# A recommender's pairwise layer and its MLP on one core: from four chunks of 512 rows to eight of 256, with items of two steps

## The chip, the core and the metric

The kernel runs on 1 of the 8 cores of a Trainium2 chip. A core has the engines PE (TensorE, matrix products, which write to PSUM), DVE (VectorE), ACT (ScalarE), POOL (GpSimd, which issues the gathers here) and SP (SyncE, which issues the plain DMAs). Each works through a program of its own in order, and they wait for each other by semaphores. The metric is device microseconds (us), the median of three runs. The profiled execution is a run of its own.

## The reference

For 2048 rows, 32 embedding rows of 64 numbers are gathered from 32 tables. For each of the 496 pairs of fields (i, j) a value is formed with a 64x64 matrix of that pair. The 496 values and 16 dense inputs go through a three-layer MLP:

```python
e = jnp.stack([tbl_0[ids[:, 0]], ..., tbl_31[ids[:, 31]]], axis=1)      # 2048 x 32 x 64
row, col = np.triu_indices(32, k=1)
p, q = e[:, row], e[:, col]
z = jnp.einsum('bni,oni,bno->bn', p, kernel, q)                          # 2048 x 496
h = jnp.concatenate([z, dense_ctx], axis=1)                              # 2048 x 512
h = jnp.maximum(h @ W_top1 + b_top1, 0.0)                                # 512
h = jnp.maximum(h @ W_top2 + b_top2, 0.0)                                # 256
y = h @ W_top3
```

All arrays are float32.

## The kernel before

The rows are worked off in 4 chunks of 512 (`CHUNK`). Fields are handled in twos: two fields of 64 numbers fill the 128 partitions. For each two, POOL gathers 8 pieces of 128 rows x 64 (L258) into one of 4 `landing` slots, PE transposes four 128x128 blocks into the PSUM tile `x_ps` (`transpose_two`, L267), ACT copies that to `xt` (L379) and, rounded to fp32r, to `x_hi` (L384) (`take_two`), and DVE makes the remainder `x_lo` = `xt` - `x_hi` (`split_two`, L457). The weights K are split into a rounded and a remainder part in the same way (`round_k`, `split_k`), once, in 16 parts of 8 steps.

A chunk has 128 steps (`STEPS`). One step (`contract`, L278) is 3 pairs of matmuls: the two of a pair use the upper and the lower 64 rows of the array, with K's 64x128 weights and 512 columns of data, and write a PSUM bank each. The three pairs add K_hi x_hi, K_lo x_hi and K_hi x_lo. DVE then multiplies the 128x1024 result by the other field's `xt` into `product` (`multiply`, L463). `t_ps` has 3 slots (`T_SLOTS`), so the contraction of step g waits for the product of step g - 3. A unit is two steps. `sum_unit` (L295) adds the products over partitions with a 0/1 matrix `selector`, as four float32 matmuls on four groups of 32 columns. After every second unit PE sums two older units, the newest of which is the unit before the present one. A block of 16 units fills one `z_ps`, which ACT copies out (`take_block`) and SP stores to a scratch in HBM.

The order of all this is fixed by tables that every engine reads: `TWO_AT` says ahead of which unit the transposes, copies and split of a two stand. DVE does `split_two` ahead of the products of that unit. In the first chunk (`FIRST_TWO_AT`) three twos stand ahead of the first step, and K's parts are split between the first four of them (`K_BEFORE_TWO`). K's raw parts are loaded into 4 slots that lie in `xt` (`k_raw`), so later loads on SP wait for a split.

In the last chunk SP loads the MLP's weights and the stored z over K's place once `mlp_steps` steps are done, ACT and DVE split them in pieces (`PIECE_UNITS`), and then the MLP runs in chunks of 512 rows (L323 on).

Of the kernel before, what the change touches and what calls it, by code (L numbers as in the profile page):

```python
# [11 lines left out]
P = 128  # L12
# [4 lines left out]
CHUNK = 512  # L17
CHUNKS = B // CHUNK
TILES = CHUNK // P
M = FIELDS // 2  # L20

# [6 lines left out]
STEPS = []  # L28
for m in range(M):
    if m % 2:  # L30
        STEPS.append(("own", m, m))
    STEPS += [("row", m, k) for k in range(m)]
NS = len(STEPS)
UNITS = NS // 2
BLOCKS = 4 * UNITS * 2 // P
UNITS_PER_BLOCK = UNITS // BLOCKS


def contracted(s):

    kind, m, _ = STEPS[s]
    return (m, m) if kind == "row" else (m - 1, m)


def first_step(m):
    return min(s for s in range(NS) if m in contracted(s))


def last_contraction(m):
    return max(s for s in range(NS) if m in contracted(s))  # L50


def last_factor(m):
    return max(s for s, (kind, n, k) in enumerate(STEPS) if (k == m if kind == "row" else m in (n - 1, n)))


def z_row(s, group, h):
    unit = s // 2
    return P * (unit // UNITS_PER_BLOCK) + 32 * (2 * (s % 2) + group) + 2 * (unit % UNITS_PER_BLOCK) + h
# [3 lines left out]
DENSE_ROWS = [z_row(s, g, 1 - h) for s, (kind, _, _) in enumerate(STEPS) if kind == "own" for g, h in ((0, 1), (1, 0))]  # L63
assert len(DENSE_ROWS) == DENSE


K_PARTS = NS // 8
K_COLS = 8 * P
K_SLOTS = 4
# [3 lines left out]
PRODUCT_SLOTS = 5  # L73
X_SLOTS = 4


TWO_AT = {}
for m in range(M):
    TWO_AT[m] = (0, max(first_step(m) // 2 - 3, 0)) if m > 2 else (-1, 58 + 2 * m)
FIRST_TWO_AT = {m: (0, max(first_step(m) // 2 - (1 if m < 9 else 3), 0)) for m in range(M)}  # L80


K_BEFORE_TWO = {0: 5, 1: 9, 2: 13, 3: 16}

# [12 lines left out]

def build(nc, ids, dense_t, tables, kern, w1, b1, w2, b2, w3, out):
    z_dram = nc.dram_tensor("z_scratch", [CHUNKS, BLOCKS, P, CHUNK], F32, kind="Internal").ap()

    ctx = ExitStack()
    with ctx:
# [11 lines left out]
        ids_sb = [sb(f"ids_sb{h}", [P, TILES, FIELDS], I32) for h in range(2)]  # L114
# [33 lines left out]
        mlp_steps = -(-(2 * (4 * H1 + 4 * H2) + (CHUNKS + 2) * BLOCKS * CHUNK) // (2 * P))  # L148

        t_ps = ctx.enter_context(nc.psum_tensor("t_ps", [P, T_SLOTS, 2, CHUNK], F32))  # L150
        x_ps = ctx.enter_context(nc.psum_tensor("x_ps", [P, CHUNK], F32))
        z_ps = ctx.enter_context(nc.psum_tensor("z_ps", [P, CHUNK], F32))

        ids_loaded = [sem(f"ids_loaded{c}") for c in range(CHUNKS)]
# [10 lines left out]
        k_loaded = [sem(f"k_loaded{s}") for s in range(K_SLOTS)]  # L165
# [7 lines left out]
        z_loaded = [sem(f"z_loaded{c}") for c in range(CHUNKS)]  # L173
# [15 lines left out]
        mlp_pieces += [(z_raw[:, c], z_hi[:, c % 2], z_lo[:, c]) for c in range(1, CHUNKS)]  # L189
        assert len(mlp_pieces) == len(PIECE_UNITS) + CHUNKS - 1  # L190
# [4 lines left out]
        def _(sp):  # L195
            def load_ids(c):
                if c >= 2:

                    sp.wait_ge(transposed, (c - 1) * M)
                rows = ids[c * CHUNK:(c + 1) * CHUNK, :]  # L200
                sp.dma_start(ids_sb[c % 2][:], rows.rearrange("(t p) f -> p t f", p=P)).then_inc(ids_loaded[c], 16)

            def load_k(n):
                if n >= K_SLOTS:
                    sp.wait_ge(k_split_done, n - K_SLOTS + 1)
                sp.dma_start(k_raw[:, n % K_SLOTS, :], kern[n]).then_inc(k_loaded[n % K_SLOTS], 16)

            def finish_block(c, b):
                sp.wait_ge(z_copied, c * BLOCKS + b + 1)
                sp.dma_start(z_dram[c, b], z_stage[:]).then_inc(z_stored, 16)  # L210
                sp.wait_ge(z_stored, (c * BLOCKS + b + 1) * 16)
                for n, row in enumerate(DENSE_ROWS):
                    if row // P == b:
                        sp.dma_start(z_dram[c, b, row % P:row % P + 1, :], dense_t[n:n + 1, c * CHUNK:(c + 1) * CHUNK])\
                          .then_inc(dense_stored, 16)

            def load_z(c):
                sp.wait_ge(dense_stored, 16 * DENSE * (c + 1))
                sp.dma_start(z_raw[:, c], z_dram[c].rearrange("b p n -> p b n")).then_inc(z_loaded[c], 16)

            load_ids(0)
            for n in range(K_PARTS):
                load_k(n)
            load_ids(1)
# [15 lines left out]
            sp.wait_ge(y_made, CHUNKS)  # L240
            sp.dma_start(out.rearrange("(c n) o -> c (n o)", c=CHUNKS), y_sb[0:97:32, :]).then_inc(y_stored, 16)
# [3 lines left out]
        def _(pool):  # L245
# [4 lines left out]
            for c in range(CHUNKS):  # L250
                pool.wait_ge(ids_loaded[c], 16)
# [12 lines left out]
        def _(pe):  # L264
# [289 lines left out]
```

## Time and profile before

| | us |
|---|---|
| median of 3 runs (lowest, highest) | 853.68 (852.64, 854.83) |
| profiled execution, its own time | 852.04 |
| span of the profile | 850.2 |
| PE matmul busy | 761.5 (90%) |
| DVE busy | 677.7 (80%) |
| POOL busy | 496.8 (58%) |
| ACT busy | 131.6 (15%) |

The chain that ended last is 71% PE, 10% POOL, 8% DVE and 8% issue. Matmuls overlap in a pipeline, and the recorded duration of one is longer than the distance to the next, so PE's busy share says that it always has something in flight and not that it could do no more. The steps of the argument are therefore read from start times in the timeline.

### The profile page before, as it was taken

The page shows a single profiled execution, that of the slowest core. Times are in us where ns is not written, and L with a number is a line of the kernel's source. Part 1 is how long each engine was busy: PE and PEld are TensorE (multiplying, and loading weights), DVE is VectorE, ACT ScalarE, POOL GpSimd, SP SyncE. Part 2 cuts the span into 40 slices and gives each one's busy share as a digit, 9 for nine tenths or more (in the row PEclk, how much of TensorE's full clock was granted, in tenths as well). Part 3 has the DMA queues.
Part 4 walks back from the last instruction along what each step waited for, and adds up shares of the span by engine and source line. Part 5 has one row for each costly group of instructions (what it writes and reads, how often), then busy time and mean ns, then how long its engine had stood idle before and what let it go on. Part 6 is the DMA issues. An engine that isn't in the chain of part 4 may idle for free.

```text
span 850.2 us, 13581 instructions
## 1 busy us (share of the span) xinstructions
PE 761.5 (90%) x5680; PEld 410.3 (48%) x5680; DVE 677.7 (80%) x623; ACT 131.6 (15%) x209; POOL 496.8 (58%) x518
## 2 busy tenths in 40 slices
PE   0257999999999999999999999999999999989997
PEld 0134444454545454454554444545444444445885
DVE  3556878888988888899988888989888888996321
ACT  3511110010121110001210101001210000112542
POOL 6777777774677777744777777546777760000000
PEclk9979999999999999999999999999999999999999
DMA  7611111111111111110111111111111134001000
GB/s 244 199 25 27 28 40 27 38 28 27 25 40 27 40 30 40 28 30 16 40 27 27 43 28 41 21 29 24 40 27 40 28 87 175 14 1 58 5 0 1
DMA packets 28821, 36.44 MB, mean 43 GB/s; under 512 B 13396, under 2 KB 13908, under 8 KB 28760
## 3 DMA queue, kind: packets, MB, share of 16 engines
q0 software_dynamic: 16384, 16.81, 9.3%
q1 hardware_dynamic: 12376, 18.76, 6.5%
q8 instruction: 45, 0.74, 0.4%
q14 instruction: 16, 0.13, 0.0%
HBM read 31.33 MB, written 4.33 MB: 42 GB/s over the span
## 4 chain that ended last, share of the span: by engine, by line
PE 71%; POOL 10%; issue 8%; DVE 8%; ACT 3%; DMA 1%; DVEq 0%; ACTq 0%
PE t_ps L291 34%; PE z_ps L302 25%; POOL landing L258 10%; DVE product L469 7%; PE x_ps L274 4%; ACT x_hi L384 2%; PE t_ps L331 2%; PE t_ps L333 2%; PE t_ps L332 2%; PE t_ps L347 1%; PE t_ps L346 1%; PE t_ps L345 1%; ACT xt L379 0%; DVE w_lo L475 0%; DMA landing<-tbl,ids_sb 0%
## 5 line engine op out<-in xcount | busy, mean ns | idle before, releaser
L469 DVE TENSOR_TENSOR product<-t_ps,xt 128x1024 f32<-128x1024 f32 x512 | 593.5, 1217 | 33.8 <-PE t_ps L291 30.1
L258 POOL DMA_INDIRECT landing<-tbl,ids_sb x512 | 496.1, 969 | 201.8 <-issue 152.8
L291 PE MATMUL t_ps<-x_hi,k_split 64*128 64x512 f32 x2048 | 351.8, 421 | 27.0 <-DVE product L469 25.7
L291 PEld LDWEIGHTS t_ps<-x_hi,k_split 64*128 64x128 f32 x2048 | 176.0, 188 | 177.5 <-DVE product L469 142.5
L302 PE MATMUL z_ps<-product,selector 128*32 128x512 f32 x2048 | 246.5, 598 | 1.3 <-DVE product L469 1.2
L291 PE MATMUL t_ps<-x_lo,k_split 64*128 64x512 f32 x1024 | 204.3, 394 | 0.0
L379 ACT ACTIVATE xt<-x_ps 128x512 f32<-128x512 f32 x64 | 38.3, 598 | 613.1 <-PE x_ps L274 613.1
L302 PEld LDWEIGHTS z_ps<-product,selector 128*32 128x32 f32 x2048 | 53.4, 109 | 125.1 <-issue 83.7
L291 PEld LDWEIGHTS t_ps<-x_lo,k_split 64*128 64x128 f32 x1024 | 98.2, 187 | 22.2
L460 DVE TENSOR_TENSOR x_lo<-xt,x_hi 128x512 fp32r<-128x512 f32 x64 | 44.4, 694 | 77.2 <-ACT x_hi L384 76.4
L274 PE MATMUL x_ps<-identity,landing 128*128 128x128 f32 x256 | 44.5, 300 | 54.6 <-DMA landing<-tbl,ids_sb 54.6
L274 PEld LDWEIGHTS x_ps<-identity,landing 128*128 128x128 f32 x256 | 28.4, 146 | 95.3 <-issue 53.7
L384 ACT ACTIVATE x_hi<-x_ps 128x512 fp32r<-128x512 f32 x64 | 38.0, 593 | 0.0
L493 DVE TENSOR_TENSOR h_lo<-h_raw,h_hi 128x512 fp32r<-128x512 f32 x16 | 11.1, 691 | 29.6 <-ACT h_hi L427 29.6
L331 PE MATMUL t_ps<-z_hi,w_hi 128*128 128x512 f32 x64 | 25.0, 391 | 0.0
L333 PE MATMUL t_ps<-z_hi,w_lo 128*128 128x512 f32 x64 | 24.9, 389 | 0.0
L332 PE MATMUL t_ps<-z_lo,w_hi 128*128 128x512 f32 x64 | 24.9, 389 | 0.0
L453 DVE TENSOR_TENSOR k_split<-xt,k_split 128x1024 fp32r<-128x1024 f32 x16 | 18.9, 1221 | 6.6 <-ACT k_split L368 6.5
L390 ACT ACTIVATE z_stage<-z_ps 128x512 f32<-128x512 f32 x16 | 9.7, 604 | 59.2 <-PE z_ps L302 59.2
L475 DVE TENSOR_TENSOR z_lo<-z_raw,z_hi 128x2048 fp32r<-128x2048 f32 (+1 forms) x5 | 9.3, 1861 | 10.6 <-ACT z_hi L401 10.6
L368 ACT ACTIVATE k_split<-xt 128x1024 fp32r<-128x1024 f32 x16 | 16.0, 1056 | 4.9 <-DMA xt<-kern 4.9
L425 ACT ACTIVATE h_raw<-t_ps,b_sb 128x512 f32<-128x512 f32 x16 | 11.0, 689 | 18.8 <-PE t_ps L333 18.8
(27 smaller groups left out, 128.9 us busy)
## 6 DMA issues: line engine op xcount, KB each, us to landing
xt<-kern SPq DMA_DIRECT2D x16, 512.0 KB, 4.8
landing<-tbl,ids_sb POOLq DMA_INDIRECT x512, 2.4
z_scratch<-z_stage SPq DMA_DIRECT2D x16, 256.0 KB, 2.0
z_raw<-z_scratch SPq DMA_DIRECT2D x4, 1024.0 KB, 10.3
z_scratch<-dense_t SPq DMA_DIRECT2D x64, 2.0 KB
w_raw<-w SPq DMA_DIRECT2D x1, 1024.0 KB, 5.7
w_raw<-w SPq DMA_DIRECT2D x1, 512.0 KB, 6.9
ids_sb<-ids SPq DMA_DIRECT2D x4, 64.0 KB, 2.2
```

Of the source, the lines that this page charges most:

```text
L258: pool.indirect_dma_start(out=landing[:, n % LANDING, t, a, :], out_offset=None, in_=tables[2 * m + a][:, :], in_offset=bass.IndirectOffse ...
L274: last = pe.transpose(x_ps[:, t * P:(t + 1) * P], landing[:, n % LANDING, t].rearrange("p a d -> p (a d)"), identity[:])
L291: last = pe.matmul(t_ps[:, g % T_SLOTS, half, :], k_split[rows, s, part, :], x[rows, slots[half], :], start=first, stop=final)
L302: last = pe.matmul(z_ps[32 * i:32 * i + 32, :], selector[:, 30 - 2 * r:62 - 2 * r], product[:, g % PRODUCT_SLOTS, i % 2, :], start=(r == 0 ...
L331: pe.matmul(bank, w1_hi[:, k, out_cols], z_hi[:, c % 2, k, :], start=(k == 0), stop=False)
L332: pe.matmul(bank, w1_hi[:, k, out_cols], z_lo[:, c, k, :], start=False, stop=False)
L333: last = pe.matmul(bank, w1_lo[:, k, out_cols], z_hi[:, c % 2, k, :], start=False, stop=(k == BLOCKS - 1))
L379: act.activation(xt[:, m, :], x_ps[:], ACT.Copy)
L384: act.activation(x_hi[:, n % X_SLOTS, :], x_ps[:], ACT.Copy).then_inc(hi_made, 1)
L453: dve.tensor_tensor(k_split[:, 8 * n:8 * n + 8, 1, :], k_raw[:, n % K_SLOTS, :].rearrange("p (s o) -> p s o", o=P), k_split[:, 8 * n:8 * n ...
L460: dve.tensor_tensor(x_lo[:, n % X_SLOTS, :], xt[:, m, :], x_hi[:, n % X_SLOTS, :].bitcast(F32), op=ALU.subtract).then_inc(lo_made, 1)
L469: dve.tensor_tensor(product[:, g % PRODUCT_SLOTS], t_ps[:, g % T_SLOTS], factor, op=ALU.mult)\
```

## The change

The chunk becomes 256 rows, so there are 8, and fields are handled in fours: 4 fields x 2 tiles of 128 rows are again 8 gathers, 4 transposes, two copies of 128x512 and one split of 128x512 (`transpose_four`, `take_four`, `split_four`). What was a step of 512 columns becomes an item of two steps of 256 columns each (`ITEMS`): two steps of neighbouring twos, mostly with the same other field. An item is 6 pairs of matmuls of 256 columns in place of 3 pairs of 512, and one product of 128x1024. A chunk has 64 items. In all there are 512 items as there were 512 steps, and 64 fours as there were 64 twos.

```diff
-CHUNK = 512
+CHUNK = 256
...
+ITEMS = []
+FIRST_ITEM = []
+for q in range(FOURS):
+    FIRST_ITEM.append(len(ITEMS))
+    a, b = 2 * q, 2 * q + 1
+    if q % 2:
+        ITEMS.append((("own", b - 2, None), ("own", b, None)))
+        ITEMS.append((("row", b - 2, a - 2), ("row", b, a)))
+    ITEMS += [(("row", a, k), ("row", b, k)) for k in range(a)]
...
-K_SLOTS = 4
...
-PRODUCT_SLOTS = 5
-X_SLOTS = 4
+PRODUCT_SLOTS = 9
+X_SLOTS = 3
+SUM_EVERY, SUM_AT = 4, 2
+FOUR_AT = (-10, -6, -2, 2, 10, 18, 30, 42)
+FIRST_FOUR_AT = (-1, -1, 3, 7, 14, 22, 30, 42)
...
-K_BEFORE_TWO = {0: 5, 1: 9, 2: 13, 3: 16}
+K_BEFORE_FOUR = (4, 8, 12, 16)
-PIECE_UNITS = (49, 52, 55, 58, 61)
+PIECE_ITEMS = (48, 51, 54, 57, 60)
...
+def units_at(g):
+
+    if g % SUM_EVERY != SUM_AT:
+        return ()
+    return [u for u in ((g - 6) // 2, (g - 4) // 2) if u >= 0]
```

`FOUR_AT` gives the item after which the four of a chunk is transposed (negative numbers lie in the chunk before). Each of its entries leaves 2 when divided by 4, which is where the sums stand. The sums after item g take the units of items g - 6 to g - 3, where those before took the two units ahead of the present one.

```diff
+            def contract(g):
...
+                for half, step in enumerate(ITEMS[j]):
+                    for k, x, first, final in ((k_hi, x_hi, True, False), (k_lo, x_hi, False, False), (k_hi, x_lo, False, True)):
+                        for group, two in enumerate(contracted(step)):
+                            rows = halves[group]
+                            last = pe.matmul(t_ps[:, g % T_SLOTS, group, half, :], k[(2 * j + half) // K_STEPS][rows, (2 * j + half) % K_STEPS, :],
+                                             x[rows, (c * FOURS + two // 2) % X_SLOTS, two % 2, :], start=first, stop=final)
...
+            for g in range(TOTAL):
+                contract(g)
+                for u in units_at(g):
+                    sum_unit(u)
+                for c, q in fours_at(g):
+                    transpose_four(c, q)
...
+            for g in range(-1, TOTAL):
+                if g >= 0:
+                    multiply(g)
+                for c, q in fours_at(g):
+                    while c == 0 and q < len(K_BEFORE_FOUR) and done < K_BEFORE_FOUR[q]:
+                        split_k(done)
+                        done += 1
+                    split_four(c, q)
```

K is kept in 8 pairs of tensors, and each raw part is loaded to where its remainder part will stand, so no load waits for a slot:

```diff
+        for n in range(K_TENSORS):
+            k_hi.append(sb(f"k_hi{n}", [P, K_STEPS, P], F32R, pair_phase))
+            k_phase = ExitStack()
+            k_raw.append(sb(f"k_raw{n}", [P, K_STEPS, P], F32, k_phase))
+            k_phase.close()
+            k_lo.append(sb(f"k_lo{n}", [P, K_STEPS, P], F32R, pair_phase))
...
             def load_k(n):
-                if n >= K_SLOTS:
-                    sp.wait_ge(k_split_done, n - K_SLOTS + 1)
-                sp.dma_start(k_raw[:, n % K_SLOTS, :], kern[n]).then_inc(k_loaded[n % K_SLOTS], 16)
+                sp.dma_start(k_part(k_raw, n),
+                             kern[n].rearrange("p (s o) -> p s o", o=P)).then_inc(k_loaded[n], 16)
```

The ids are loaded in two DMAs instead of four. The MLP, the number of stored blocks (16) and of dense rows keep their work; the stored blocks are put together to 512 rows in HBM, and the MLP's loads start after item 40 of the last chunk's 64.

On PE, between two groups of sums of before (L302 the sums, L291 contraction, L274 the transposes of a two):

```order
L302 MATMUL z_ps<-product,selector 32x512 x8
L291 MATMUL t_ps<-x_hi,k_split 128x512 x4
L291 MATMUL t_ps<-x_lo,k_split 128x512 x2
L291 MATMUL t_ps<-x_hi,k_split 128x512 x4
L291 MATMUL t_ps<-x_lo,k_split 128x512 x2
L274 MATMUL x_ps<-identity,landing 128x128 x4
L291 MATMUL t_ps<-x_hi,k_split 128x512 x4
L291 MATMUL t_ps<-x_lo,k_split 128x512 x2
L291 MATMUL t_ps<-x_hi,k_split 128x512 x4
L291 MATMUL t_ps<-x_lo,k_split 128x512 x2
L302 MATMUL z_ps<-product,selector 32x512 x8
```

On PE in the changed program, around a four (L345 the sums, L316 the transposes, L334 contraction; the rows from L316 on are one item):

```order
L334 MATMUL t_ps<-x_lo,k_hi 128x256 x2
L345 MATMUL z_ps<-product,selector 32x512 x8
L316 MATMUL x_ps<-identity,landing 128x128 x4
L334 MATMUL t_ps<-x_hi,k_hi 128x256 x2
L334 MATMUL t_ps<-x_hi,k_lo 128x256 x2
L334 MATMUL t_ps<-x_lo,k_hi 128x256 x2
L334 MATMUL t_ps<-x_hi,k_hi 128x256 x2
L334 MATMUL t_ps<-x_hi,k_lo 128x256 x2
L334 MATMUL t_ps<-x_lo,k_hi 128x256 x2
```

Transposes that stood either behind the sums or in the middle between two of them now always stand behind the sums, and each pair of matmuls is half as long.

On DVE of before, in the first chunk (L453 a part of K, L460 `x_lo`, L469 products):

```order
L453 TENSOR_TENSOR k_split<-xt,k_split 128x8x128 x4
L460 TENSOR_TENSOR x_lo<-xt,x_hi 128x512
L453 TENSOR_TENSOR k_split<-xt,k_split 128x8x128 x4
L460 TENSOR_TENSOR x_lo<-xt,x_hi 128x512
L469 TENSOR_TENSOR product<-t_ps,xt 128x1024 x2
L453 TENSOR_TENSOR k_split<-xt,k_split 128x8x128 x3
L460 TENSOR_TENSOR x_lo<-xt,x_hi 128x512
L469 TENSOR_TENSOR product<-t_ps,xt 128x1024 x4
```

On DVE of the changed program, at the same place (L489 a part of K, L495 `x_lo`, L518 products):

```order
L489 TENSOR_TENSOR k_lo<-k_raw,k_hi 128x1024 x4
L495 TENSOR_TENSOR x_lo<-xt,x_hi 128x512
L518 TENSOR_TENSOR product<-t_ps,xt 128x1024 x4
L489 TENSOR_TENSOR k_lo<-k_raw,k_hi 128x1024 x4
L495 TENSOR_TENSOR x_lo<-xt,x_hi 128x512
L518 TENSOR_TENSOR product<-t_ps,xt 128x1024 x4
L489 TENSOR_TENSOR k_lo<-k_raw,k_hi 128x1024 x4
L495 TENSOR_TENSOR x_lo<-xt,x_hi 128x512
L518 TENSOR_TENSOR product<-t_ps,xt 128x1024 x7
```

The first products now follow the second four instead of the third two, and the third and fourth group of K's parts stand between products.

## Rows read from the trace of the kernel before

**Rows 1.** The page: busy us, share; granted clock in 40 slices; chain.

```profile
PE 761.5 (90%) x5680; PEld 410.3 (48%) x5680; DVE 677.7 (80%) x623; ACT 131.6 (15%) x209; POOL 496.8 (58%) x518
...
PEclk9979999999999999999999999999999999999999
...
PE 71%; POOL 10%; issue 8%; DVE 8%; ACT 3%; DMA 1%; DVEq 0%; ACTq 0%
```

**Rows 2.** Stretches: length; busy us of PE, PEld, DVE, ACT, POOL; granted clock; DMA.

```profile
42.00:241.00 199.00, 177.07 (x1342) 92.57 (x1342) 162.39 (x149) 22.04 (x40) 141.95 (x148) 0.96 0.13 30
241.00:419.00 178.00, 171.13 (x1348) 87.51 (x1344) 158.23 (x146) 19.47 (x36) 123.00 (x129) 1.00 0.14 31
...
776.00:851.00 75.00, 68.34 (x312) 54.31 (x308) 20.43 (x23) 32.58 (x44) 0.00 (x0) 0.99 0.05 18
```

**Rows 3.** Timeline: start, duration, engine, line, operation, count, idle before.

```profile
448.56 1.92 PE L302 MATMUL z_ps<-product,selector 128*32 128x512 f32 x16
...
450.98 0.40 PE L291 MATMUL t_ps<-x_lo,k_split 64*128 64x512 f32 x2
...
451.43 4.62 DVE L469 TENSOR_TENSOR product<-t_ps,xt 128x1024 f32<-128x1024 f32 x4 [0.42 <-PE t_ps L291]
...
452.37 0.41 PE L291 MATMUL t_ps<-x_lo,k_split 64*128 64x512 f32 x2
...
452.70 0.74 PE L291 MATMUL t_ps<-x_hi,k_split 64*128 64x512 f32 x4
...
453.61 1.92 PE L302 MATMUL z_ps<-product,selector 128*32 128x512 f32 x16
...
455.46 0.66 PE L274 MATMUL x_ps<-identity,landing 128*128 128x128 f32 x4
...
457.27 0.69 DVE L460 TENSOR_TENSOR x_lo<-xt,x_hi 128x512 fp32r<-128x512 f32 x1 [1.23 <-ACT x_hi L384]
...
457.88 4.61 DVE L469 TENSOR_TENSOR product<-t_ps,xt 128x1024 f32<-128x1024 f32 x4
...
459.16 0.72 PE L291 MATMUL t_ps<-x_hi,k_split 64*128 64x512 f32 x4 [0.78 <-DVE product L469]
...
460.05 1.92 PE L302 MATMUL z_ps<-product,selector 128*32 128x512 f32 x16
```

**Rows 4.** Timeline of PE: two groups of sums, transposes in the middle.

```profile
431.45 1.92 PE L302 MATMUL z_ps<-product,selector 128*32 128x512 f32 x16
...
434.89 0.66 PE L274 MATMUL x_ps<-identity,landing 128*128 128x128 f32 x4
...
437.07 1.92 PE L302 MATMUL z_ps<-product,selector 128*32 128x512 f32 x16
```

**Rows 5.** Timeline of PE: a stretch of the MLP.

```profile
778.36 0.39 PE L331 MATMUL t_ps<-z_hi,w_hi 128*128 128x512 f32 x1
778.59 0.39 PE L332 MATMUL t_ps<-z_lo,w_hi 128*128 128x512 f32 x1
```

**Rows 6.** Timeline of PE in the start-up: contraction.

```profile
41.41 1.05 PE L291 MATMUL t_ps<-x_hi,k_split 64*128 64x512 f32 x4
42.26 0.63 PE L291 MATMUL t_ps<-x_lo,k_split 64*128 64x512 f32 x2
```

**Rows 7.** Timeline of PE in the start-up: transposes.

```profile
30.83 1.11 PE L274 MATMUL x_ps<-identity,landing 128*128 128x128 f32 x4 [11.15 <-DMA landing<-tbl,ids_sb]
38.91 1.12 PE L274 MATMUL x_ps<-identity,landing 128*128 128x128 f32 x4 [6.96 <-DMA landing<-tbl,ids_sb]
```

**Rows 8.** Timeline of DVE in the start-up.

```profile
41.91 2.36 DVE L469 TENSOR_TENSOR product<-t_ps,xt 128x1024 f32<-128x1024 f32 x2
44.19 3.48 DVE L453 TENSOR_TENSOR k_split<-xt,k_split 128x1024 fp32r<-128x1024 f32 x3
```

**Rows 9.** The page: the gathers' group; busy, mean ns, idle before.

```profile
L258 POOL DMA_INDIRECT landing<-tbl,ids_sb x512 | 496.1, 969 | 201.8 <-issue 152.8
```

**Rows 10.** Timeline of DVE: the last products.

```profile
772.34 3.47 DVE L469 TENSOR_TENSOR product<-t_ps,xt 128x1024 f32<-128x1024 f32 x3
```

More of the change, by code:

```diff
@@ L20 @@
 M = FIELDS // 2
[L28 to L34, printed above, removed]
+FOURS = M // 2
+WIDE = 512
+WIDES = B // WIDE
+ITEMS = []
[7 more added lines that the diff above has]
+    ITEMS += [(("row", a, k), ("row", b, k)) for k in range(a)]
@@ L35, with contracted @@
+N_ITEMS = len(ITEMS)
+TOTAL = CHUNKS * N_ITEMS
+NS = 2 * N_ITEMS
+UNITS = N_ITEMS // 2
 BLOCKS = 4 * UNITS * 2 // P
 UNITS_PER_BLOCK = UNITS // BLOCKS
-def contracted(s):
-    kind, m, _ = STEPS[s]
+ITEMS_PER_BLOCK = 2 * UNITS_PER_BLOCK
+def contracted(step):
+    kind, m, _ = step
     return (m, m) if kind == "row" else (m - 1, m)
[L45 to L50, printed above, removed]
@@ L53, in last_factor, with factors, last_contraction @@
[L53 to L63, printed above, removed]
+def factors(step):
+    kind, m, k = step
+    return (k, k) if kind == "row" else (m - 1, m)
+def last_contraction(q):
+    return max(j for j, item in enumerate(ITEMS) for step in item for m in contracted(step) if m // 2 == q)
@@ L64, with last_factor, z_place @@
+def last_factor(q):
+    return max(j for j, item in enumerate(ITEMS) for step in item for m in factors(step) if m // 2 == q)
+def z_place(j, half, group, h):
+    unit = j // 2
+    return (2 * (unit // UNITS_PER_BLOCK) + half,
+            32 * (2 * (j % 2) + group) + 2 * (unit % UNITS_PER_BLOCK) + h)
+DENSE_ROWS = [z_place(j, half, g, 1 - h) for j, item in enumerate(ITEMS) for half, (kind, _, _) in enumerate(item)
+              if kind == "own" for g, h in ((0, 1), (1, 0))]
 assert len(DENSE_ROWS) == DENSE
-K_PARTS = NS // 8
+Z_ROWS = 2 * BLOCKS
@@ new lines, with fours_at @@
+X_SLOTS = 3
[4 more added lines that the diff above has]
+PIECE_ITEMS = (48, 51, 54, 57, 60)
+def fours_at(g):
+    return [(c, q) for c in range(CHUNKS) for q in range(FOURS)
+            if g == c * N_ITEMS + FOUR_AT[q] and c or g == FIRST_FOUR_AT[q] and not c]
+def units_at(g):
+    if g % SUM_EVERY != SUM_AT:
+        return ()
+    return [u for u in ((g - 6) // 2, (g - 4) // 2) if u >= 0]
@@ new lines, in finish_block, with load_z @@
+                sp.wait_ge(z_stored, (n + 1) * 16)
+                if part:
+                    for n, (rows, row) in enumerate(DENSE_ROWS):
+                        if rows // 2 == b:
+                            sp.dma_start(z_dram[w, rows, row:row + 1, :], dense_t[n:n + 1, w * WIDE:(w + 1) * WIDE])\
+                              .then_inc(dense_stored, 16)
+            def load_z(w):
+                sp.wait_ge(dense_stored, 16 * DENSE * (w + 1))
+                sp.dma_start(z_raw[:, w], z_dram[w].rearrange("b p n -> p b n")).then_inc(z_loaded[w], 16)
```

359 lines of the change are left out of this document (169 added, 190 removed).

## The prediction

> **What bounds the kernel now.** First the page: PE has a matmul in flight 90% of the span and holds 71% of the chain, DVE is busy 80% [rows 1]. Neither is full, so I went on to stretches: the second 512 rows take from 241 to 419, 178.0 us, at full clock, the first 512 take 199 after a start of 42, the MLP 75 [rows 2]. A steady chunk is 32 groups of four steps, each closed by the sums of two units. So the unit of the argument is the distance from one group of sums to the next, read from start times in the timeline.
>
> Without transposes it is 453.61 - 448.56 = 5.05 [rows 3]. Its parts: sums 1.85 (453.61 to 455.46). The next step's third pair starts at 450.98, 0.57 after the sums' end at 450.41: two pairs of 0.23 and 0.11 for weights that nothing hid. DVE takes that result 0.45 later (451.43). PE waits for this product, since `t_ps` has three slots, and goes on 1.27 later (452.70). That step and the change to the sums take 0.91 (453.61). 0.57 + 0.45 + 1.27 + 0.91 + 1.85 = 5.05. So the loop runs once through DVE, and DVE itself idles 0.42 there. The distance between pairs is (452.37 - 450.98) / 6 = 0.231.
>
> With transposes behind the sums it is 460.05 - 453.61 = 6.44 [rows 3]: from the transposes over both copies to `x_lo` 1.81, to the next product 0.61, to the PE step that waits for it 1.28, that step 0.89, the sums 1.85. DVE idles 1.23 in it, because `x_lo` stands ahead of products whose inputs are long ready. With transposes in the middle between sums it is only 437.07 - 431.45 = 5.62 [rows 4], since DVE still has products in hand meanwhile.
>
> **The change, part by part.** *Pairs of 256 columns.* There are as many columns, but twice as many pairs, so everything hangs on their distance p. A pair now costs 0.231. 512 columns at 2.4 GHz stream in 0.213, so 0.018 is on top. In the start-up two pairs take 42.26 - 41.41 = 0.85 [rows 6], 0.425 each, which is 512 columns at the lower level of 1.2 GHz and nothing more (the granted clock is below full there, slice 3 [rows 1]). So the surplus shows only at the high level. If it is a fixed part of each pair, p = 0.107 + 0.018 = 0.124; if it grows with the columns, p = 0.231 / 2 = 0.115. No row here has a pair of 256. The bounds are 0.107 (stream alone; I see no reason for less) and 0.14 for the case that weights, whose unhidden load takes 0.11 by the sum above, don't quite hide behind a stream just as long. I take 0.12, between the two readings.
>
> A rule of the Trainium skill speaks against that ("TensorE: Matmul & The Clock Gate", Part 3, The mechanism): weight loads overlap running matmuls only where the row group differs. By it every pair would show its weights. The trace disagrees: in the MLP all 128 rows are used, and matmuls with new weights still follow at 0.23 [rows 5], not 0.32. I give that rule its rival below.
>
> *The group without transposes.* 0.11 + 5p to the last pair of the item's six; DVE takes it 0.45 - 0.107 = 0.34 after its start, as the last stream is shorter; 1.27; the waiting item 0.21 + 6p; sums 1.85. Together 3.78 + 11p = 5.10 against 5.05. PE alone needs 24p + 0.11 + 0.10 + 1.85 = 4.94, so DVE stays in the loop. DVE's own four products take 4.6.
>
> *Sums of older units.* They wait for no product any more. But the item just ahead of them already waits for the product three back, and at the start of the sums DVE has three products less the 1.0 of that item in hand, 2.4, as now (product 453.7 to 454.8 and the rest of the one before it [rows 3]). So this part costs and brings nothing. If it failed to do even that, 0.1 per group would be lost.
>
> *Transposes behind the sums.* 1.81 + 0.61 + 1.28 + (0.20 + 6p) + 1.85 = 5.75 + 6p = 6.47. The copies and the split are of the same size (128x512), so their rows hold. Each of the 64 fours now pays this, while some of the 64 twos pay 5.62. The skill's rule that a change of the tiling mode drains TensorE ("TensorEngine Tiling (Array Packing)", Key Properties) would make this a gain: beside the sums a four needs one change fewer. The rows say that this is small beside what DVE loses: 0.57 more than a plain group in the middle, 1.39 more behind the sums.
>
> In each chunk one four (after item 62) must also wait with its `x_hi` for the contraction of item 63, which uses that slot last, as there are 3 slots: 0.4.
>
> *A steady chunk of 256 rows* is 16 groups, 8 with a four: 8 x 5.10 + 8 x 6.47 + 0.4 = 93.0, where 256 rows take 178.0 / 2 = 89.0 now. Gathers take (496.1 + 152.8) / 512 = 1.27 each [rows 9], 8 x 64 of them 650 in all or 81 a chunk, so POOL stays below 93.
>
> *The start.* Product 0 follows the transposes at 38.91 by 3.0 [rows 7, 8]. It now needs only the second ones, at 30.83: 33.8. Four items at half clock (6 x 0.213 = 1.3 each) end at 39. Then DVE splits four parts of K at 3.48 / 3 = 1.16 [rows 8] and the `x_lo`, to 44.3, though the gather was there; product 4 at 46; four items and the first sums at half clock, 9, to 55; four more parts and the `x_lo`, to 60; product 8 at 61.5. Then 56 items, 14 groups with 7 fours: 14 x 5.10 + 7 x 1.37 = 81, so chunk 0 ends at 143. Bounds: 134, where K's parts hide in the waits for gathers, and 148, where two more groups fall to half clock. K's unthrottled loads can delay the first gathers by a microsecond or two, inside these bounds. 512 rows are done at 143 + 93 = 236, where before it was 241.
>
> *The sum.* Chunk 0 ends at 143, six chunks of 93.0 bring 701. The last has three fours less in it and none of the slot wait (-4.5) but five MLP pieces on DVE at about a product's 1.13, of which the 0.5 DVE has free per group hides half (+2.5): 91.0, so 792. Before, the last product starts at 774.6 and ends at 775.8 [rows 10]. The MLP itself has the same work in the same order: 75 both times [rows 2]. Its loads now start after item 40, 24 items or 33 us ahead of the end, and the first piece is needed 8 items or 11 us on; before, 56 steps or 78 us stood there. No row here says when they land, so up to 5 us of lateness are part of my range. That is 16 more, on the profiled execution's 852.0: 868. This execution lies 1.6 below the median and inside the runs' spread, so I leave it at **867**.
>
> **Rivals.** *The start wins more than the groups lose.* Place: chunk 0. If K's parts hide in the gather waits it ends at 134, a gain of 9. It decides only if a short pair also costs hardly more than its stream: at p = 0.107 the groups are 4.96 and 6.39, the chunk 91.2, and 6.9 chunks give back 12. 868 - 9 - 12 = 847. For it: before, product 0 stood waiting for a gather [rows 7], so there is time to hide work in. Against it: the K parts stand between products on an in-order engine, and no pair in the trace comes at the pure stream. The point is p below 0.11 together with chunk 0 ending before 136.
>
> *DVE no longer starves behind the sums,* because the older sums let it run with a full store. That would take its idle time from each four, 64 x 0.9 = 57, so 811. It needs more than 2.8 us of products in hand at the sums; three slots allow 2.4.
>
> *No change:* p = 0.107 with the start as I have it, 856, or p = 0.115 (5.05, 6.44, chunk 92.3) with chunk 0 at 136, 856.
>
> *Weights show.* At p = 0.14 PE becomes the bound of the plain group (24 x 0.14 + 2.06 = 5.42) and the other is 6.59; chunk 96.5, 24 more, 892. For it: weights are in flight 48% of the span already [rows 1], and the load takes as long as the stream. Against it: the MLP rows.
>
> By the skill's overlap rule alone p would be 0.231 again: a group 7.6 and a four 0.6, a chunk 126, some 1095.
>
> **How the numbers follow.** I give 0.56 to the forecast with its own range 857 to 881, 0.12 to weights that show a little and 0.02 to p = 0.231, 0.10 to no change, 0.17 to the start that wins and 0.03 to the fed DVE. A measurement of this kernel tells 0.3% from no change, 2.6 us around 853.7. Faster has 0.20, the same 0.10, slower 0.70. The range reaches from 847 to 892 and leaves some 0.15 outside, on both sides.
>
> **What would show it.** In the changed profile, contraction's matmul starts: a distance of 0.12 within an item. Distances between groups of sums of 5.1, and 6.5 where transposes follow them, with DVE idle some 1.2 ahead of `x_lo` in each. Chunks 93 apart. First product at 34, the ninth near 61. A chunk nearer 91 and a start below 136 would make me wrong towards faster; pairs at 0.14 or a PE that never waits for a product, towards slower. If groups with a four came at 5.7, DVE would be fed and my reading of the three slots wrong.

## The result, and the profile after

The changed kernel takes 867.14 us (865.46 to 869.0), the one before 853.93 beside it: a ratio of 1.0156, 95% interval 1.0129 to 1.0184. It is slower. The profiled execution has a span of 864.4 and a time of its own of 866.17, against 850.2 and 852.04: 14.2 more in the span.

The page after, as [rows 1], and the group of `x_lo` (busy, mean ns of one | idle time of DVE ahead of it and what ended it):

```profile
PE 767.7 (89%) x8752; PEld 522.6 (60%) x8752; DVE 675.5 (78%) x623; ACT 132.8 (15%) x209; POOL 500.2 (58%) x518
...
PE 71%; DVE 12%; issue 8%; ACT 5%; POOL 2%; DMA 1%; DVEq 0%; ACTq 0%
...
L495 DVE TENSOR_TENSOR x_lo<-xt,x_hi 128x512 fp32r<-128x512 f32 x64 | 44.3, 693 | 90.6 <-ACT x_hi L421 90.6
```

PE's share of the chain has stayed at 71%, DVE's has gone from 8% to 12%. DVE's busy time is the same, 675.5 against 677.7. What has grown is a wait: DVE stands 90.6 ahead of `x_lo` until ACT has `x_hi`. The page of before has this for it:

```profile
L460 DVE TENSOR_TENSOR x_lo<-xt,x_hi 128x512 fp32r<-128x512 f32 x64 | 44.4, 694 | 77.2 <-ACT x_hi L384 76.4
```

Where it happened, by stretches (length; busy us of PE, PEld, DVE, ACT, POOL; granted clock; DMA), as [rows 2]:

```profile
34.00:143.00 109.00, 91.18 (x1062) 63.60 (x1058) 89.26 (x81) 16.02 (x25) 83.70 (x84) 0.94 0.13 29
143.00:235.60 92.60, 86.61 (x1056) 57.76 (x1056) 78.76 (x74) 9.89 (x18) 65.33 (x69) 1.00 0.14 32
698.40:790.00 91.60, 85.05 (x1028) 55.34 (x1028) 82.30 (x75) 11.38 (x17) 18.29 (x20) 1.00 0.20 66
790.00:865.00 75.00, 68.47 (x312) 54.46 (x312) 20.43 (x23) 32.58 (x44) 0.00 (x0) 0.99 0.06 18
```

The first 512 rows are done at 235.6 instead of 241: 5.4 won. The last product ends at 790.0 (the first starts at 34.5, the first of the second chunk at 143.0, those of the later chunks 92.6 apart to 698.4), so the other 1536 rows take 554.4 where they took 775.8 - 241 = 534.8: 19.6 lost. From there to the end it is 74.4 in both. 19.6 - 5.4 = 14.2, the whole difference.

Inside a chunk, the timeline of two groups of sums, as [rows 3]:

```profile
451.24 1.92 PE L345 MATMUL z_ps<-product,selector 128*32 128x512 f32 x16
...
454.11 4.62 DVE L518 TENSOR_TENSOR product<-t_ps,xt 128x1024 f32<-128x1024 f32 x4 [0.44 <-PE t_ps L334]
...
456.30 1.92 PE L345 MATMUL z_ps<-product,selector 128*32 128x512 f32 x16
...
461.36 1.92 PE L345 MATMUL z_ps<-product,selector 128*32 128x512 f32 x16
...
463.21 0.66 PE L316 MATMUL x_ps<-identity,landing 128*128 128x128 f32 x4
...
465.02 0.69 DVE L495 TENSOR_TENSOR x_lo<-xt,x_hi 128x512 fp32r<-128x512 f32 x1 [1.23 <-ACT x_hi L421]
...
465.63 3.48 DVE L518 TENSOR_TENSOR product<-t_ps,xt 128x1024 f32<-128x1024 f32 x3
...
466.90 0.39 PE L334 MATMUL t_ps<-x_hi,k_hi 64*128 64x256 f32 x2 [0.69 <-DVE product L518]
...
467.81 1.92 PE L345 MATMUL z_ps<-product,selector 128*32 128x512 f32 x16
```

Without transposes 456.30 - 451.24 = 5.06. With them 6.45: the transposes at 463.21 are 1.85 after the sums' start, `x_lo` follows 1.81 later with DVE idle 1.23, the next product 0.61 later, the PE item that waits for it 1.27 later, and the next sums 0.91 after that, at 467.81. The distance between pairs is read from the first and last of 13 intervals in between, (455.10 - 453.55) / 13 = 0.119:

```profile
453.55 0.28 PE L334 MATMUL t_ps<-x_hi,k_hi 64*128 64x256 f32 x2
...
455.10 0.28 PE L334 MATMUL t_ps<-x_hi,k_lo 64*128 64x256 f32 x2
```

In the start, products 0, 4 and 8 begin at 34.54, 46.54 and 59.81, and K's parts stand between them (DVE):

```profile
34.54 5.03 DVE L518 TENSOR_TENSOR product<-t_ps,xt 128x1024 f32<-128x1024 f32 x4 [1.83 <-PE t_ps L334]
39.48 4.62 DVE L489 TENSOR_TENSOR k_lo<-k_raw,k_hi 128x1024 fp32r<-128x1024 f32 x4
...
46.54 3.64 DVE L518 TENSOR_TENSOR product<-t_ps,xt 128x1024 f32<-128x1024 f32 x3 [1.83 <-PE t_ps L334]
51.62 1.23 DVE L518 TENSOR_TENSOR product<-t_ps,xt 128x1024 f32<-128x1024 f32 x1 [1.44 <-PE t_ps L334]
52.76 4.62 DVE L489 TENSOR_TENSOR k_lo<-k_raw,k_hi 128x1024 fp32r<-128x1024 f32 x4
...
59.81 1.22 DVE L518 TENSOR_TENSOR product<-t_ps,xt 128x1024 f32<-128x1024 f32 x1 [1.83 <-PE t_ps L334]
```

### The profile page after: what moved, and what is told of

Its sections match the earlier page's. It is cut to its first block, busy times and chain, and to the rows that moved or that the text cites. A ratio compares the mean times of both kernels' runs of the same rounds, so it can differ in the third digit from the quotient of the medians.

```text
span 864.4 us, 19729 instructions
## 1 busy us (share of the span) xinstructions
PE 767.7 (89%) x8752; PEld 522.6 (60%) x8752; DVE 675.5 (78%) x623; ACT 132.8 (15%) x209; POOL 500.2 (58%) x518
## 4 chain that ended last, share of the span: by engine, by line
PE 71%; DVE 12%; issue 8%; ACT 5%; POOL 2%; DMA 1%; DVEq 0%; ACTq 0%
PE t_ps L334 33%; PE z_ps L345 27%; DVE product L518 10%; PE x_ps L316 4%; ACT x_hi L421 4%; POOL landing L299 2%; PE t_ps L371 2%; PE t_ps L372 2%; PE t_ps L373 2%; DVE k_lo L489 1%; ACT xt L416 1%; PE t_ps L385 1%; PE t_ps L387 1%; PE t_ps L386 1%; DVE x_lo L495 1%
## 5 line engine op out<-in xcount | busy, mean ns | idle before, releaser
L518 DVE TENSOR_TENSOR product<-t_ps,xt 128x1024 f32<-128x1024 f32 x512 | 591.8, 1217 | 36.3 <-PE t_ps L334 35.6
L334 PE MATMUL t_ps<-x_hi,k_hi 64*128 64x256 f32 x2048 | 319.5, 308 | 59.6 <-DVE product L518 43.8
L334 PE MATMUL t_ps<-x_hi,k_lo 64*128 64x256 f32 x2048 | 292.4, 281 | 0.0
L334 PE MATMUL t_ps<-x_lo,k_hi 64*128 64x256 f32 x2048 | 292.1, 281 | 0.0
L334 PEld LDWEIGHTS t_ps<-x_hi,k_hi 64*128 64x128 f32 x2048 | 197.4, 189 | 145.5 <-DVE product L518 122.2
L345 PE MATMUL z_ps<-product,selector 128*32 128x512 f32 x2048 | 246.5, 598 | 2.1 <-DVE product L518 2.1
L334 PEld LDWEIGHTS t_ps<-x_hi,k_lo 64*128 64x128 f32 x2048 | 198.3, 189 | 0.0
L334 PEld LDWEIGHTS t_ps<-x_lo,k_hi 64*128 64x128 f32 x2048 | 198.0, 189 | 0.0
L495 DVE TENSOR_TENSOR x_lo<-xt,x_hi 128x512 fp32r<-128x512 f32 x64 | 44.3, 693 | 90.6 <-ACT x_hi L421 90.6
L345 PEld LDWEIGHTS z_ps<-product,selector 128*32 128x32 f32 x2048 | 53.4, 109 | 96.2 <-DVE product L518 40.1
L316 PEld LDWEIGHTS x_ps<-identity,landing 128*128 128x128 f32 x256 | 27.4, 143 | 80.2 <-issue 69.7
L316 PE MATMUL x_ps<-identity,landing 128*128 128x128 f32 x256 | 42.9, 291 | 29.1 <-DMA landing<-tbl,ids_sb 29.1
L489 DVE TENSOR_TENSOR k_lo<-k_raw,k_hi 128x1024 fp32r<-128x1024 f32 x16 | 18.8, 1221 | 7.0 <-ACT k_hi L408 6.9
```

The lines of the kernel that those rows point to most:

```text
L316: last = pe.transpose(x_ps[:, a, t * P:(t + 1) * P], landing[:, n % LANDING, t, 2 * a:2 * a + 2].rearrange("p a d -> p (a d)"), identity[:])
L334: last = pe.matmul(t_ps[:, g % T_SLOTS, group, half, :], k[(2 * j + half) // K_STEPS][rows, (2 * j + half) % K_STEPS, :], x[rows, (c * FOU ...
L345: last = pe.matmul(z_ps[32 * i:32 * i + 32, :], selector[:, 30 - 2 * r:62 - 2 * r], product[:, g % PRODUCT_SLOTS, 2 * group:2 * group + 2, ...
L489: dve.tensor_tensor(k_part(k_lo, n), k_part(k_raw, n), k_part(k_hi, n).bitcast(F32), op=ALU.subtract)\
L495: dve.tensor_tensor(x_lo[:, n % X_SLOTS], xt[:, 2 * q:2 * q + 2, :], x_hi[:, n % X_SLOTS].bitcast(F32), op=ALU.subtract).then_inc(lo_made, 1)
L518: dve.tensor_tensor(out, t, x, op=ALU.mult).then_inc(products_done, 1)
```

## The experiments

The theory: the loss is the place of the transposes and of the split that goes with them. Behind the sums, `x_lo` reaches DVE 1.23 before its input, and on an in-order engine the products behind it wait too. Rivals: the short pairs cost it (twice as many, at a distance of which only the sum was known), or the older sums, or K's split in the first chunk. Times below are medians; a ratio is to the kernel before on the same chip, which took 853.4 to 853.9.

### Only the place of the transposes, in the kernel before

A chunk has sixteen twos, and seven of them stood in the middle between sums. Six of these seven go behind the sums, and nothing else changes:

```diff
+TWO_AT.update({0: (-1, 59), 1: (-1, 61), 2: (-1, 63), 6: (0, 5), 10: (0, 21), 14: (0, 45)})
```

> The kernel before with six of the seven twos that stood in the middle between sums moved by one unit to stand right behind them, as all do in the changed kernel; columns, start and sums stay. My theory: each moved two goes from 5.7 to 6.44, 6 x 0.75 = 4.5 in each of the three later chunks, 13 to 15 in all: 868, a chunk 182 to 183. With the 0.4 of the slot wait this is nearly all that a steady chunk of the changed kernel costs more (2 x 92.6 - 178 = 7.2). Rival (the loss of the changed kernel is that of the shorter pairs): 854 to 858.

It took 868.21, ratio 1.0175 (1.0158 to 1.0192), with pairs of 512 columns, newer sums and K's split as before. 512 rows take 183.2 where they took 178.0 [rows 2]:

```profile
426.00:609.20 183.20, 171.64 (x1348) 87.38 (x1344) 157.57 (x146) 19.46 (x36) 123.78 (x129) 1.00 0.15 30
```

The 5.2 are not all the price of the place. In the kernel before, the 32 groups of a chunk are 16 of 5.04, 9 of 6.44 and 7 of 5.62. Here they are 17 of 5.04, 14 of 6.44 and one of 7.36. Six moved twos cost 6 x 0.82 = 4.9, by 6.44 - 5.62 = 0.82 of [rows 3, 4]. The two that stays in the middle now shares a group with a moved one, and that saves 5.62 - 5.04 = 0.6. And in one group the sums end at 440.03 and the transposes then wait for a gather, which costs 0.9:

```profile
440.95 0.65 PE L275 MATMUL x_ps<-identity,landing 128*128 128x128 f32 x4 [0.84 <-DMA landing<-tbl,ids_sb]
```

The changed kernel needs 2 x 92.6 = 185.2 for 512 rows, 7.2 more than the one before, in 16 groups of 5.06, 14 of 6.46 and 2 of 6.88 (those with the slot wait). By the same distances the place of all seven is 7 x 0.82 = 5.7 of that, and two slot waits of 0.42 are 0.8. The rest, some 0.6, is 0.02 or 0.03 in each plain group and 0.01 in each with a four.

### Only the place, in the changed kernel

Each four goes to the middle between sums, the first four of a chunk two items later and the other four two items earlier:

```diff
-FOUR_AT = (-10, -6, -2, 2, 10, 18, 30, 42)
+FOUR_AT = (-8, -4, 0, 4, 8, 16, 28, 40)
```

> The fours of later chunks are transposed two items after the sums in place of right behind them (items -8, -4, 0, 4, 8, 16, 28, 40); DVE still makes the remainder right after the product of that item. My theory: two more items stand ready for DVE while ACT copies, so a group with a four costs PE's own work, 4.94 + 0.59 + 0.2 for two more changes of weights and mode = 5.7, as the middle place did before (5.62): some 822 us. Rival (the 6.46 comes from x_lo standing in DVE's order anywhere): no gain, 862 to 870.

821.49, ratio 0.9627 (0.9611 to 0.9643): 46 less than the changed kernel, and 32 less than the kernel before, which has only some of its transposes there. A chunk takes 86.0. The chain and two groups of sums with transposes between them:

```profile
PE 90%; DVE 4%; POOL 2%; issue 2%; DMA 1%; ACT 1%; DVEq 0%
```

```profile
393.10 1.92 PE L345 MATMUL z_ps<-product,selector 128*32 128x512 f32 x16
...
398.79 1.92 PE L345 MATMUL z_ps<-product,selector 128*32 128x512 f32 x16
```

5.69 instead of 6.45, and PE holds 90% of the chain.

### The transposes left, only DVE's split later

If it is DVE's place in line and not the transposes' place on PE, then it must be enough to let DVE do two products more before `split_four`, from the second chunk on:

```diff
-                for c, q in fours_at(g):
+                for c, q in [x for x in fours_at(g) if x[0] == 0] + [x for x in fours_at(g - 2) if x[0]]:
```

> DVE makes the remainder of a four two products later; PE's order, the transposes behind the sums and the copies stay. My theory (DVE in its order stands before x_lo while products whose inputs are ready wait behind it, 1.2 us in each four): a group with a four loses that wait and costs the plain loop plus the transposes, 5.06 + 0.59 = 5.65 to 5.7 in place of 6.46. 61 fours (those of later chunks) x 0.77 = 47 less, some 820 us, and DVE's idle time ahead of x_lo is nearly gone outside the start. Rival (the place behind the sums is dear for PE itself, by changes of mode or because the copies hold x_ps): groups with a four stay at 6.4, the time within 5 us of 867.

822.44, ratio 0.9639 (0.9623 to 0.9655). DVE where two groups with a four follow each other, and PE's sums there:

```profile
390.36 2.35 DVE L518 TENSOR_TENSOR product<-t_ps,xt 128x1024 f32<-128x1024 f32 x2 [0.43 <-PE t_ps L334]
392.63 0.68 DVE L495 TENSOR_TENSOR x_lo<-xt,x_hi 128x512 fp32r<-128x512 f32 x1
393.23 2.35 DVE L518 TENSOR_TENSOR product<-t_ps,xt 128x1024 f32<-128x1024 f32 x2
396.01 2.35 DVE L518 TENSOR_TENSOR product<-t_ps,xt 128x1024 f32<-128x1024 f32 x2 [0.43 <-PE t_ps L334]
398.28 0.68 DVE L495 TENSOR_TENSOR x_lo<-xt,x_hi 128x512 fp32r<-128x512 f32 x1
```

```profile
392.55 1.92 PE L345 MATMUL z_ps<-product,selector 128*32 128x512 f32 x16
...
398.20 1.92 PE L345 MATMUL z_ps<-product,selector 128*32 128x512 f32 x16
```

`x_lo` now starts with no idle time before it, right behind two products, and the distance between sums is 5.65. Where a plain group follows, the two take 5.65 + 5.12 = 10.77 in place of 6.45 + 5.06 = 11.51. The transposes haven't moved on PE, so of the two readings (place on PE, place on DVE) this keeps the second.

The same edit in the kernel before, one unit later:

```diff
+                    late = twos_at(*divmod(c * UNITS + u - 1, UNITS)) if c or u else []
-                    for cc, m in twos_at(c, u):
+                    for cc, m in [x for x in late if x[0]] + [x for x in twos_at(c, u) if x[0] == 0]:
```

> The kernel before, with the remainder of a two (chunks 1 to 3) made one unit, two products, later, and nothing else. My theory: its 27 groups of 6.44 in three chunks fall to 5.05 + 0.59 = 5.64, 0.8 x 27 = 22 less and a few at 5.77 give 0.1 more each: 853.9 - 23 = 831. Rival (the wait of x_lo in before is paid for somewhere else, in the gathers or in the sums): within 5 us of 854.

831.85, ratio 0.9749 (0.9733 to 0.9766). 512 rows take 171.4, and the wait ahead of `x_lo` falls from 76.4 to 43.1. The 43.1 all lie in the start, ahead of 240; from 250 to 700, where the kernel before waits 28.8, nothing is left. So the kernel before carried the same stall, in fewer places. The run also bounds what the rest of the change costs: with the split late, 512 rows take 171.4 at 512 columns and 2 x 86.0 = 172.0 at 256, 0.6 more. By their distances alone the shorter pairs would cost 24 x 0.119 - 12 x 0.231 = 0.08 a group, 2.7 for 512 rows. Why only 0.6 of it shows isn't settled by these runs.

### K's parts earlier

Seven of K's 16 parts are split ahead of the first four, eight ahead of the second and one ahead of the third, where the changed kernel has four ahead of each:

```diff
-K_BEFORE_FOUR = (4, 8, 12, 16)
+K_BEFORE_FOUR = (7, 15, 16, 16)
```

> The changed kernel with K's parts split earlier in the start-up: 7, 15 and 16 of them before the first, second and third four, in place of 4, 8 and 12. My theory of the start (DVE splits K between the first products while it could have done so in the waits for gathers): product 4 at 43 in place of 46.5, product 8 at 54 in place of 59.8, the first chunk ends 4 to 6 us sooner, 861 to 863 us. Rival (the start is held by the gathers and by POOL's rate of 10 us for a four): the later fours arrive as before, chunk 0 ends within 1.5 us of 143, 866 to 867.

861.12, ratio 1.0087 (1.0072 to 1.0102), 6.0 less than the changed kernel; the first chunk ends at 137.6 instead of 143.0.

```profile
21.12 9.17 DVE L489 TENSOR_TENSOR k_lo<-k_raw,k_hi 128x1024 fp32r<-128x1024 f32 x8 [0.25 <-ACT k_hi L408]
...
34.43 4.82 DVE L518 TENSOR_TENSOR product<-t_ps,xt 128x1024 f32<-128x1024 f32 x4 [1.83 <-PE t_ps L334]
...
44.88 3.64 DVE L518 TENSOR_TENSOR product<-t_ps,xt 128x1024 f32<-128x1024 f32 x3 [1.83 <-PE t_ps L334]
...
54.20 3.79 DVE L518 TENSOR_TENSOR product<-t_ps,xt 128x1024 f32<-128x1024 f32 x3 [1.32 <-PE t_ps L334]
```

Eight parts (9.17) fit into the wait for gathers ahead of the first product, which isn't later for it. Product 4 starts 1.7 earlier, product 8 5.6 earlier. Each then waits for a gather and `x_hi`, no more for K, which is why product 4 came at 44.9 and not at the expected 43.

### Newer sums

The sums one item earlier, over products newer by one item, with the transposes again behind them:

```diff
-SUM_EVERY, SUM_AT = 4, 2
-FOUR_AT = (-10, -6, -2, 2, 10, 18, 30, 42)
+SUM_EVERY, SUM_AT = 4, 1
+FOUR_AT = (-11, -7, -3, 1, 9, 17, 29, 41)
...
-    return [u for u in ((g - 6) // 2, (g - 4) // 2) if u >= 0]
+    return [u for u in ((g - 5) // 2, (g - 3) // 2) if u >= 0]
```

> The changed kernel with the sums taking the items 5 to 2 back in place of 6 to 3, as before, by moving sums and fours one item earlier. My theory (the item ahead of the sums waits for the product three back anyway, so older sums bring nothing): plain groups and groups with a four stay at 5.06 and 6.46. One four in each chunk now stands two items ahead of the last use of its slot and pays about 0.8 more, 7 x 0.8 = 5: 868 to 873. Rival (older units keep PE from waiting): each of 128 groups 0.2 or more longer, above 890.

878.38, ratio 1.029 (1.0273 to 1.0306). The groups are 5.06 and 6.46, as with older sums: that part of the theory holds, older sums bring nothing. The group with the slot wait is 7.6, 0.3 above what was expected, and something was not expected at all. At four of the seven boundaries of chunks (sums at 236.6, 425.0, 519.7 and 707.9) this group and the next together take 15.7 instead of 7.6 + 6.45 = 14.05, which is 1.65 more. Shortly before the sums between the two PE had been idle for 1.84:

```profile
235.70 0.39 PE L334 MATMUL t_ps<-x_hi,k_hi 64*128 64x256 f32 x2 [1.84 <-DVE product L518]
...
236.60 3.56 PE L345 MATMUL z_ps<-product,selector 128*32 128x512 f32 x16
```

```profile
330.61 0.39 PE L334 MATMUL t_ps<-x_hi,k_hi 64*128 64x256 f32 x2 [1.83 <-DVE product L518]
...
331.52 1.92 PE L345 MATMUL z_ps<-product,selector 128*32 128x512 f32 x16
```

```profile
231.00:237.00 6.00, 4.16 (x56) 3.41 (x59) 3.62 (x5) 1.20 (x2) 4.47 (x6) 0.98 0.12 27
237.00:241.00 4.00, 4.00 (x24) 1.18 (x18) 2.03 (x2) 0.20 (x1) 3.08 (x4) 0.61 0.13 25
```

The sixteen matmuls take 3.56 instead of 1.92, and the granted clock of 237 to 241 is 0.61: a fall to the level of 1.2 GHz after that idle time. The chunk later the same idle time (1.83) is followed by sums of 1.92, at full clock. The last product ends 11.8 later than in the changed kernel (801.8 against 790.0): four times 1.65 are 6.6, and 0.7 more of slot wait in each of 7 chunks is the other 5.

### What sets the distance of pairs

The contraction cut into matmuls of 128 columns, the weights loaded again for each. The arithmetic is the same:

```diff
+                    for cols in (slice(0, P), slice(P, 2 * P)):
...
-                                             x[rows, (c * FOURS + two // 2) % X_SLOTS, two % 2, :], start=first, stop=final)
+                                                 x[rows, (c * FOURS + two // 2) % X_SLOTS, two % 2, cols], start=first, stop=final)
```

> The changed kernel with every matmul of contraction cut in two of 128 columns, each with its weights loaded again. It tells what sets the distance of pairs. If it is the stream and a fixed part (0.053 + 0.018), pairs of 128 come at 0.07, an item's 12 pairs take 0.85 for 0.72, groups grow by 0.3, some 905 us. If the 0.12 of a 256-column pair is already the weights' load (0.107 and a little), pairs of 128 come at 0.12 too, PE is the bound with 48 x 0.12 + 2.06 = 7.8 a group, some 1200 us.

1116.44 in one run. Ten intervals lie between the first and the last of these pairs, (403.93 - 402.81) / 10 = 0.112:

```profile
402.81 0.28 PE L335 MATMUL t_ps<-x_hi,k_lo 64*128 64x128 f32 x2
...
403.93 0.28 PE L335 MATMUL t_ps<-x_lo,k_hi 64*128 64x128 f32 x2
```

```profile
307.90:430.50 122.60, 122.60 (x1830) 97.11 (x1828) 82.30 (x74) 9.89 (x18) 61.81 (x64) 1.00 0.11 23
```

128 columns stream in 0.053 at 2.4 GHz, and the pair takes twice that. So something other than the stream keeps these pairs 0.11 apart, and the 256 columns of the changed kernel (stream 0.107, distance 0.119) stand just above that. The chunk takes 122.6 with PE busy in all of it. The 0.11 is as long as the unhidden weights of the prediction. By the Trainium skill ("TensorE: Matmul & The Clock Gate", Part 2, LDWEIGHTS (loading the stationary operand)) a load of weights takes its number of columns / 1.2 in ns; for 128 columns that gives an estimate of 0.107 us. The 0.112 of the trace fits it, but doesn't show that the load sets it: a pair is also four instructions, and these runs don't separate their issue from the load. That stays open.

### A third of the contraction left out

The matmuls K_lo x_hi are left out, so a result lacks that part:

```diff
-                    for k, x, first, final in ((k_hi, x_hi, True, False), (k_lo, x_hi, False, False), (k_hi, x_lo, False, True)):
+                    for k, x, first, final in ((k_hi, x_hi, True, False), (k_hi, x_lo, False, True)):
```

> The changed kernel without the product of K's remainder with x_hi: contraction has 4 pairs an item in place of 6, a third of it left out. My theory (the loop runs through DVE and the start of the next item): a plain group falls by 4 pairs of its 11, 0.46, to 4.6, which is DVE's own four products, a group with a four by 2 pairs, 0.24, to 6.2. A chunk 5.6 less, some 822 us, though PE has 8 x 0.12 = 0.96 less work in each of 128 groups. Rival (PE's work is the bound): 123 us less, 744.

817.88 in one run. An item has two pairs less, 1024 pairs in all, whose distances of 0.119 add up to 122 of PE's time, and they bring 49. Groups are 4.58 and 6.22; DVE runs eight products back to back where it can, and still stands 1.00 ahead of `x_lo`:

```profile
312.50 0.69 DVE L495 TENSOR_TENSOR x_lo<-xt,x_hi 128x512 fp32r<-128x512 f32 x1 [1.00 <-ACT x_hi L421]
313.11 9.19 DVE L518 TENSOR_TENSOR product<-t_ps,xt 128x1024 f32<-128x1024 f32 x8
```

```profile
308.00:394.60 86.60, 72.22 (x800) 42.47 (x800) 78.41 (x73) 9.89 (x18) 63.80 (x66) 1.00 0.16 33
```

DVE is busy 78.4 of 86.6, PE 72.2. With the transposes in this place, less work on PE is hardly worth more than moving `split_four`, which leaves nothing out and takes 822.

### The better version

Two of the edits together, the split two products later and K's parts early: the two diffs above in one kernel.

> The changed kernel with the remainder of a four two products later and K's parts split earlier, both in one. If the two gains lie in different stretches (K's in the first 60 us, the other in every later group) they add: 822.4 - 6 = 816.4, between 815 and 818. If the start is then held by something that the slower groups hid, the gathers above all, less than half of the 6 is left: 819 to 822.

814.90 (814.3 to 815.25), ratio 0.9543 (0.9531 to 0.9556): 52 below the changed kernel and 39 below the one before. The gains add up: 44.7 and 6.0 alone, 52.2 together.

```profile
PE 90%; POOL 3%; DVE 3%; issue 2%; ACT 1%; DMA 1%; DVEq 0%
...
L495 DVE TENSOR_TENSOR x_lo<-xt,x_hi 128x512 fp32r<-128x512 f32 x64 | 43.8, 684 | 10.3 <-ACT x_hi L421 10.3
```

The wait ahead of `x_lo` is 10.3 of the 90.6, and PE has the chain. With the transposes in the middle and K early it is the same:

> The same with the transposes in the middle in place of the later remainder. By the same addition 821.5 - 6 = 815.5, between 814 and 817; the two ways of feeding DVE should stay within 2 us of each other, as both leave PE as the bound (24 x 0.12 + 2.05 = 4.93 a group, and 0.6 to 0.9 a four).

815.77, ratio 0.9563 (0.9541 to 0.9585).

## Why the prediction was right, and where its steps were off

The forecast was 867 and slower, with 0.70 on slower; 867.14 was measured. That the number was met so closely is luck. The sum itself gave 16 more than before (792 against 775.8), and the span has grown by 14.2 and the median by 13.2. From 868 for the profiled execution the prediction then went down to 867, although that execution lay 1.6 below its median, which asks for 1.6 more and so for some 870. What was right is the direction, the place where the time is lost, and the size within about 3. Step by step:

- *Distance of pairs*: 0.12 taken, 0.119 measured. The bounds held. But neither of the two readings between which it was taken explains it: with a fixed 0.018 on top, 128 columns would follow at 0.071, with a surplus that grows with the columns at 0.058, and they follow at 0.112. The value was right and its reason isn't settled. The MLP rows that were shown for new weights ([rows 5]) both use `w_hi`, though each loads it; the matmul behind them, with `w_lo`, starts at 778.82, 0.23 later too. So that reading holds. The prediction also read the granted clock of its half-clock pairs from slice 3, which begins at 42.5, behind them. From 41.4 to 42.5 the profile gives 1.00, and so it does from 32.8 to 38.0 in the changed kernel, where pairs of 256 columns come every 0.213. There only the distances tell the level, 1.2 GHz. The Trainium skill has a rule ("TensorE: Matmul & The Clock Gate", Part 3, The mechanism) that loads overlap matmuls only in another row group. The prediction weighed it with 1095, and the trace disagrees: with the load behind the stream a pair would take 0.107 + 0.11, and the pairs follow at 0.119.
- *Group without transposes*: 5.10 forecast, 5.06 measured. Its terms now are 1.85 + 0.70 + 0.32 + 1.28 + 0.91; the forecast had 0.02 too much in the wait of DVE for the last pair and 0.02 in the waiting item.
- *Group with a four*: 6.47 against 6.45, by the same terms. This is the step that carried the result, and two runs confirm it from both sides: the place moved on DVE alone (822.44), and the same place made in the kernel before (868.21).
- *Slot wait*: 0.4 against 0.42. *A steady chunk*: 93.0 against 92.6, which is eight times the 0.04 and eight times the 0.02.
- *Older sums*: nothing, as forecast.
- *The start*: product 0 at 33.8, measured 34.5. Behind the transposes it comes 4.8 later and not 3.0, because the first item now waits for the `x_lo` of the four just transposed, while the first step of the kernel before didn't use the two transposed last. The transposes themselves came 1.1 earlier (29.74 against 30.83), which hid most of that. Product 4 at 46 against 46.5. The next term was mis-sized: "four items and the first sums at half clock, 9" took 6.3 (46.54 to 52.85), since the first sums, at 48.74, took 1.93 and so ran at full clock. Product 8 was forecast at 61.5 and came at 59.8. It evened out by 143, because the 14 groups behind it took 83.2 and not 81: pairs come at half clock again (0.213 apart from 58.5 to 61.9), at two early fours PE waits for `x_lo` itself (1.08 and 1.14, groups of 6.84 and 6.91), and a slot wait of 0.4 falls in there too. So that the sum of 143 was met is in part errors of opposite sign.

```profile
29.74 1.12 PE L316 MATMUL x_ps<-identity,landing 128*128 128x128 f32 x4 [9.18 <-DMA landing<-tbl,ids_sb]
32.85 0.58 PE L334 MATMUL t_ps<-x_hi,k_hi 64*128 64x256 f32 x2 [1.99 <-DVE x_lo L495]
...
44.85 0.58 PE L334 MATMUL t_ps<-x_hi,k_hi 64*128 64x256 f32 x2 [5.45 <-DVE x_lo L495]
...
48.74 1.93 PE L345 MATMUL z_ps<-product,selector 128*32 128x512 f32 x16
```

- *The last chunk*: 91.0 against 91.6; the MLP's loads are not late, 74.4 for the rest as before. The last product ends at 790.0 and not at 792.
- *The rivals*: the start that wins by 9 needs K's parts in the gather waits. They aren't there in this kernel, and in the run that put them there the chunk ended at 137.6, not 134. The fed DVE needs another place for the split: with that the time became 822, where the prediction had 811. Weights that show (0.14) fell with 0.119.

What the prediction saw but didn't follow to its end: it named DVE's place in line as the price of the transposes and asked only what the change adds to it. The stall was there before, 76.4 of idle time ahead of `x_lo`, and worth 22 in that kernel (831.85) and 45 in this one.

## What to carry to other kernels

Where an in-order engine is idle ahead of one instruction while others behind it have had their inputs for long, move the waiting instruction back in that engine's order by as many as its input is late, as long as nothing needs its own result sooner. It costs one line, and here brought 45 of 867 without a change to any other engine's program. When transposes, copies and a split are moved as a block by a table, look at each engine's place of them by itself. Cutting matmuls in half cost little from 512 columns to 256, where the distance of pairs fell from 0.231 to 0.119. From 256 to 128 it hardly fell any more (0.119 to 0.112), and the added matmuls took the kernel from 867 to 1116.

## What the runs showed of the hardware

- Pairs of matmuls with new weights on 64 + 64 rows follow at 0.231 with 512 columns, 0.119 with 256 and 0.112 with 128.
- The granted clock fell after an idle time of 1.84 on PE (0.61 from 237 to 241, sums at 3.56 instead of 1.92), and the same idle time can leave it at 1.00 a chunk later. In the start of the changed kernel the first pair after an idle time of 5.45 (at 44.85) took 0.58, against 0.39 at full clock; the granted clock was 0.50 from 44.8 to 48.2 and 0.97 from 48.2 to 51.6, and the sums at 48.74 took 1.93, full clock again. The forecast had half clock there for four items and the sums.
- Leaving out a third of the contraction, 122 us of PE's pairs, moved the time by 49 us, less than 6%.
